# Projections over six pairs, their followers a pair later, and the second query block turned inside the output projection

## The diff under test

The projection's twelve parts stand two by two in pairs 0 to 5, where they stood four in pair 0 and two in each of pairs 1 to 4. What follows them moves: ScalarE copies the blocks in pairs 1, 3 and 5 (0, 2 and 4 before) and squares them in pairs 2, 4 and 6 (1, 3 and, at its end, 5 before); turn_k is in pair 4. The second query block is turned after the last weighing and not before it, and its score stands ahead of the last quarter of the output projection, where it stood ahead of the last three quarters. GpSimd copies the indices of the next tile in two steps, of sequences 0 to 2 at the tile's start and of sequence 3 at its end; it issues the gather of sequence 0 before the first rotation, and that of sequence 1 in two halves around the second rotation. The rounding of the next group's weights moves by up to a pair or two, and the start turns the third pair's keys after the second score.

```diff
@@ -196,10 +196,10 @@
         K_NEW = MISC[:, 0:GK * P]
 
 
-        HI_AT = ((6, 1), (6, 2), (6, 7), (7, 0), (7, 1), (7, 2), (0, 0), (0, 1), (0, 2), (0, 4))
-        LO_AT = ((6, 3), (6, 6), (6, 7), (7, 0), (7, 2), (7, 3), (0, 0), (0, 1), (0, 3), (0, 6))
-        L1_HI_AT = ((6, 1), (6, 4), (7, 0), (7, 1))
-        L1_LO_AT = ((6, 3), (6, 6), (7, 0), (7, 1))
+        HI_AT = ((6, 2), (6, 3), (6, 7), (7, 0), (7, 2), (7, 3), (0, 0), (0, 2), (0, 3), (0, 5))
+        LO_AT = ((6, 2), (6, 4), (6, 7), (7, 0), (7, 2), (7, 4), (0, 0), (0, 2), (0, 4), (0, 6))
+        L1_HI_AT = ((6, 2), (6, 3), (6, 7), (7, 0))
+        L1_LO_AT = ((6, 2), (6, 4), (6, 7), (7, 0))
         WO_FIRST = 2 * NBLK
 
         def half_parts(m):
@@ -488,9 +488,9 @@
             turn_q(0, 0)
             turn_keys(0, 1)
             score(0, 0)
-            turn_keys(0, 2)
             turn_q(0, 1)
             score(0, 1)
+            turn_keys(0, 2)
 
             def body(g, t, final):
                 i = g * TILES + t
@@ -499,8 +499,7 @@
                 last = final and end_of_group
                 wcount = g * HALVES + (HALVES if end_of_group else 0)
 
-                fill = [[(0, c) for c in range(KC)], [(1, 0), (1, 1)], [(1, 2), (1, 3)],
-                        [(2, 0), (2, 1)], [(2, 2), (2, 3)], [], [], []]
+                fill = [[(p // 2, 2 * (p % 2)), (p // 2, 2 * (p % 2) + 1)] for p in range(6)] + [[], []]
 
                 for p in range(PAIRS):
                     turn_probs(i, p)
@@ -514,20 +513,21 @@
                         score(i + 1, 0)
                     for k, c in fill[p] if not last else []:
                         proj(i + 1, k, (c, 1), wcount)
-                    if not last and p == 3:
+                    if not last and p == 4:
                         pe.wait_ge(sm["y_added"], CREDIT + i)
                         turn_k(i + 1)
                     if not last and p == 5:
                         turn_q(i + 1, 0)
                     if p == PAIRS - 1:
-                        if not last:
-                            turn_q(i + 1, 1)
                         project_out(i, 0, (0, REP // 2), g * HALVES + WO_FIRST + 2)
                     weigh(i, p)
                 if not last:
+                    turn_q(i + 1, 1)
+                project_out(i, 0, (REP // 2, REP // 2), g * HALVES + WO_FIRST + 2)
+                project_out(i, 1, (0, REP // 2), g * HALVES + WO_FIRST + 2)
+                if not last:
                     score(i + 1, 1)
-                project_out(i, 0, (REP // 2, REP // 2), g * HALVES + WO_FIRST + 2)
-                project_out(i, 1, (0, REP), g * HALVES + WO_FIRST + 2)
+                project_out(i, 1, (REP // 2, REP // 2), g * HALVES + WO_FIRST + 2)
 
             walk(pe, body)
 
@@ -740,9 +740,9 @@
             take_block(0, 2)
             square_block(0, 2)
             exponent(0, 0)
-            take_kT(0, 2)
             act.dma_start(y_dram[:, :], x[:, :]).then_inc(sm["y_init"], 16)
             take_qT(0, 1)
+            take_kT(0, 2)
             act.wait_ge(sm["v_zero"], 1)
             keep_v(0)
             exponent(0, 1)
@@ -756,12 +756,10 @@
                         take_kT(i, p + 3)
                     elif not last:
                         take_kT(i + 1, p + 3 - PAIRS)
-                    if not last and p in (1, 3):
-                        square_block(i + 1, p // 2)
-                    if not last and p == 3:
+                    if not last and p in (2, 4, 6):
+                        square_block(i + 1, (2, 4, 6).index(p))
+                    if not last and p == 4:
                         take_kT_new(i + 1)
-                    if not last and p in (5, 7):
-                        take_qT(i + 1, p // 6)
                     if p + 2 < PAIRS:
                         exponent(i, p + 2)
                     elif p + 2 == PAIRS and not last:
@@ -770,12 +768,13 @@
                         fill_slots(i, 1)
                     if not last and p == 5:
                         fill_slots(i + 1, 0)
-                    if not last and p in (0, 2, 4):
-                        take_block(i + 1, p // 2)
+                    if not last and p in (1, 3, 5):
+                        take_block(i + 1, (1, 3, 5).index(p))
+                    if not last and p == 5:
+                        take_qT(i + 1, 0)
                     take_o_hi(i, p)
-                    if not last and p == 5:
-                        square_block(i + 1, 2)
                     if not last and p == PAIRS - 1:
+                        take_qT(i + 1, 1)
                         keep_v(i + 1)
                         exponent(i + 1, 1)
                     if isinstance(t, int):
@@ -993,10 +992,10 @@
             dve.wait_ge(sm["sum_ready"], 3)
             dve.wait_ge(sm["pow_ready"], 3)
             scale_first(2)
-            rest_kT(0, 2)
             split_x(1)
             rest_qT(0, 1)
             minimum(0, 1)
+            rest_kT(0, 2)
 
             def body(g, t, final):
                 i = g * TILES + t
@@ -1012,23 +1011,26 @@
                         minimum(i, p + 2)
                     elif p + 2 == PAIRS and not last:
                         minimum(i + 1, 0)
-                    if not last and p == 6:
-                        mean_square(i + 1, 2)
                     if p + 3 < PAIRS:
                         rest_kT(i, p + 3)
                     elif not last:
                         rest_kT(i + 1, p + 3 - PAIRS)
                     if not last:
-                        if p in (1, 2, 4):
+                        if p in (1, 3):
                             rotate(i + 1, p // 2)
-                        if p == 3:
+                        if p == 4:
                             rest_kT_new(i + 1)
-                        if p in (1, 3):
-                            mean_square(i + 1, p // 2)
-                        if p in (5, 7):
-                            rest_qT(i + 1, p // 6)
+                        if p in (2, 4):
+                            mean_square(i + 1, p // 2 - 1)
+                        if p == 5:
+                            rest_qT(i + 1, 0)
                     take_o(i, p)
+                    if not last and p == 5:
+                        rotate(i + 1, 2)
+                    if not last and p == 6:
+                        mean_square(i + 1, 2)
                     if not last and p == PAIRS - 1:
+                        rest_qT(i + 1, 1)
                         minimum(i + 1, 1)
                     if fixed:
                         rest_weights(g, t, p, final)
@@ -1121,10 +1123,10 @@
                                          bass.IndirectOffsetOnAxis(ap=step_idx[:, b * LC + c:b * LC + c + 1], axis=0)
                                          ).then_inc(kv_in[b], 16)
 
-            def take_indices(t, nth):
+            def take_indices(t, b0, b1, nth):
 
                 pool.nop(nofuse=True)
-                G.tensor_copy(step_idx[:, :], row_base[:, bass.ds(t * (ROWS * LC), ROWS * LC)]
+                G.tensor_copy(step_idx[:, b0 * LC:b1 * LC], row_base[:, bass.ds(t * (ROWS * LC) + b0 * LC, (b1 - b0) * LC)]
                               ).then_inc(sm["step_idx_ready"], 1)
                 pool.wait_ge(sm["step_idx_ready"], nth)
                 pool.nop(nofuse=True)
@@ -1179,15 +1181,14 @@
                 G.tensor_scalar(row_base[q, :], pages_f[q, :].rearrange("p (a j) -> p a j", j=PPC)[:, :, j],
                                 float(PSIZE), in_page[q, 0:1], ALU.mult, ALU.add).then_inc(sm["idx_ready"], 1)
             pool.wait_ge(sm["idx_ready"], 1 + PPC)
-            take_indices(0, 1)
+            take_indices(0, 0, ROWS, 1)
             gather(0, 0, LC)
             G.memset(v_own[:, :, :], 0.0).then_inc(sm["v_zero"], 1)
             rotate_sum(0, 0)
             make_rstd(0, 1)
-            gather(1, 0, LC // 2)
+            gather(1, 0, LC)
             pool.wait_ge(sm["rot_ready"], 2)
             make_rstd(0, 2)
-            gather(1, LC // 2, LC // 2)
             gather(2, 0, LC)
             pool.wait_ge(sm["const_ready"], 2)
             make_table(1, 1)
@@ -1198,31 +1199,35 @@
                 last = final and fixed and t == TILES - 1
                 tn = 0 if fixed and t == TILES - 1 else t + 1
 
-                def next_values(b):
+                def next_values(b, first=0, n=LC):
                     pool.wait_ge(sm["pv_done"], CREDIT + i * PAIRS + b * GK + GK)
                     pool.nop(nofuse=True)
-                    gather(b, 0, LC)
+                    gather(b, first, n)
 
                 b = ROWS - 1
+                if not last:
+                    if fixed and t == TILES - 1:
+
+                        G.tensor_scalar(row_base[:, :], row_base[:, :], float(TOKENS_CACHED), 0.0, ALU.add, ALU.add
+                                        ).then_inc(sm["base_ready"], 1)
+                        pool.wait_ge(sm["base_ready"], g + 1)
+                    for row in range(b):
```

(17 more changed lines are left out.)

## The program it belongs to

```python
q = rope(rmsnorm(x @ Wq.T)); k = rope(rmsnorm(x @ Wk.T)); v = x @ Wv.T      # 32 query heads, 8 key heads, D = 128
kc = k_cache[block_table]; vc = v_cache[block_table]                          # 512 cached keys for each of 32 sequences
scores = q @ concat([kc, k]).T * SCALE                                        # masked by length, 32 new keys each
x = x + softmax(scores) @ concat([vc, v]) @ Wo.T
x = x + x @ W.T + 2 * lora(x)                                                 # top 2 of 8 experts, once at the end
```

## Where the time went without the edit

| what | value |
|---|---|
| time, median of 3 (lowest to highest) | 1397.46 us (1395.92 to 1397.71) |
| the profiled execution: its time, its span | 1395.63 us, 1393.8 us |
| PE busy | 1293.8 us (93%) |
| PEld / DVE / ACT / POOL busy | 1167.6 / 942.6 / 885.7 / 911.5 us |
| granted TensorE clock, mean | 0.991 |

### Profiler output for the unedited kernel

How to read it: one execution, slowest core, us unless ns; L and a number is a source line. 1 busy time by engine, 2 the same in 40 slices (tenths; PEclk the granted TensorE clock), 3 DMA queues, 4 the chain that set the end, 5 groups by cost and what they waited for, 6 DMA issues and landing times. The chain is left out here.

```text
span 1393.8 us, 29063 instructions
## 1 busy us (share of the span) xinstructions
PE 1293.8 (93%) x8896; PEld 1167.6 (84%) x8896; DVE 942.6 (68%) x2235; ACT 885.7 (64%) x2412; POOL 911.5 (65%) x1100
## 2 busy tenths in 40 slices
PE   4699999998899999999899999999999999999999
PEld 3688888987789888888888888888888889888887
DVE  7576766667686666667766667766757766666744
ACT  5466666666576666667656666666756666666640
POOL 6567766666866666676666776667667666666600
PEclk9799999999999999999999999999999999999999
DMA  6554444445555444544655543454555444444511
GB/s 211 199 178 139 122 144 144 136 144 185 154 164 169 131 150 133 152 137 150 194 154 167 152 139 118 138 150 146 173 177 170 140 145 140 140 144 137 153 61 61
DMA packets 73253, 207.13 MB, mean 149 GB/s; under 512 B 12177, under 2 KB 12465, under 8 KB 73009
## 3 DMA queue, kind: packets, MB, share of 16 engines
q0 software_dynamic: 40960, 134.25, 33.1%
q1 hardware_dynamic: 31392, 69.53, 15.0%
q10 hardware_dynamic: 816, 2.29, 0.4%
HBM read 195.77 MB, written 12.36 MB: 149 GB/s over the span
## 5 line engine op out<-in xcount | busy, mean ns | idle before, releaser
L1120 POOL DMA_INDIRECT kv_rows<-in_kv,step_idx x512 | 525.1, 1026 | 167.3 <-issue 136.0
L462 PEld LDWEIGHTS O<-pT,kv_rows 128*128 128x128 f32 x2048 | 261.2, 192 | 53.6 <-ACT pT L674 37.5
L462 PE MATMUL O<-pT,kv_rows 128*128 128x128 f32 x2048 | 275.2, 277 | 31.2 <-ACT pT L674 29.0
L687 ACT ACTIVATE soft<-soft,min_all 128x544 f32<-128x544 f32 x256 | 191.4, 748 | 146.4 <-DVE min_all L882 145.4
L674 ACT ACTIVATE pT<-PT 128x640 f32<-128x640 f32 x256 | 179.5, 701 | 120.5 <-PE PT L451 120.4
L181 PE MATMUL SX<-kT,qT_hi 128*128 128x288 f32 (+1 forms) x1024 | 225.4, 309 | 4.7 <-DVE qT_lo L916 4.7
L882 DVE CUSTOM_DVE_ANT_0 soft<-SX,mask 128x544 f32<-128x544 f32 x256 | 184.6, 721 | 64.0 <-PE SX L181 62.3
L1148 POOL TENSOR_TENSOR rope_u<-rope_u,rope_v 128x512 f32<-128x512 f32 (+1 forms) x94 | 104.3, 1109 | 169.2 <-DVE rope_v L863 167.6
L898 DVE TENSOR_TENSOR oT_lo<-O,oT_hi 128x128 fp32r<-128x128 f32 x256 | 73.9, 288 | 165.6 <-ACT oT_hi L681 165.6
L902 DVE TENSOR_TENSOR kT<-KT,kT 128x512 fp32r<-128x512 f32 x256 | 175.5, 685 | 14.1 <-ACT kT L646 13.7
L407 PE MATMUL KT<-ident,kv_rows 128*128 128x128 f32 x1024 | 157.5, 277 | 25.8 <-DMA kv_rows<-in_kv,step_idx 20.5
(11 more groups left out here) (206 smaller groups left out, 2460.7 us busy)
## 6 DMA issues: line engine op xcount, KB each, us to landing
mask<-mask_rows SPq DMA_DIRECT2D x64, 272.0 KB, 4.2
stage<-in_wqkv SPq DMA_DIRECT2D x22, 512.0 KB, 4.3
x_raw<-in_xT SPq DMA_DIRECT2D x32, 256.0 KB, 4.8
kv_rows<-in_kv,step_idx POOLq DMA_INDIRECT x512, 3.8
stage<-in_wo SPq DMA_DIRECT2D x16, 512.0 KB, 3.9
y_tile<-y_running SPq DMA_DIRECT2D x32, 256.0 KB, 4.4
y_running<-y_tile SPq DMA_DIRECT2D x31, 256.0 KB, 3.6
out<-kv_rows SPq DMA_DIRECT2D x8, 256.0 KB, 2.0
```

Of the source, the lines that this page charges most:

```text
L462: nc.tensor.matmul(O[:, 0:P], kv_rows[:, b, c, GK * D + h * D:GK * D + (h + 1) * D], pT[:, c * P:(c + 1) * P], start=c == 0, stop=False)
L687: nc.scalar.activation(probs[:, p % 2, 0:KEYS], scores[:, p % 2, :], ACT.Exp, bias=min_all[:, p:p + 1], scale=-1.0, accum_out=den[:, p:p + ...
L1120: G.indirect_dma_start(kv_rows[:, b, c, :], None, kv[:, :], bass.IndirectOffsetOnAxis(ap=step_idx[:, b * LC + c:b * LC + c + 1], axis=0)). ...
```

## Forecast, written ahead of the run

The prediction took TensorE to bound the kernel, busy 1293.8 of 1393.8 us. Its terms, 13 + 9 + 4 - 6 = 20 us gained, gave 1378 us, with a range from 1357 to 1402 us.

## Measured

Slower: a run takes 3.0% more time than it did.

| | before | changed |
|---|---|---|
| time, median (lowest to highest) | 1396.11 us (1394.53 to 1399.33), 10 runs | 1435.67 us (1433.85 to 1447.16), 9 runs |
| ratio, with its 95% interval | 1 | 1.0299 (1.0274 to 1.0325) |
| profiled execution: time, span | 1395.63 us, 1393.8 us | 1440.1 us, 1438.2 us |
| PE busy, and the rest of the span | 1293.8 us, 100.0 us | 1322.9 us, 115.3 us |

The change makes the kernel 3.0% slower. The page of the changed kernel begins as follows (engines with busy us and share of the span; then the granted clock of TensorE in 40 slices, in tenths).

A forecast was written before the change was run, and what follows sets the result against it.

The forecast's parts named there:

- TensorE's work stays, so the time moves only by its waits: Whole kernel: TensorE, busy 1293.8 of 1393.8 us, keeps all its work; time moves only by its waits and the start.
- The sum: Whole kernel: gains of 13, 9 and 4 us less a loss of 6 us make 20 us faster.
- ScalarE's squares: Second query block's squares move from pair 5 into pair 6, behind the copy of the probabilities that they delayed.
- The wait for the copied probabilities: Weighing, about 0.9 us in nearly each of 31 tiles: 0.5 us a tile left, 29 becomes 16, a gain of 13 us.
- the copy of the output: Pair 6: the moved squares delay it, and the first quarter of the output projection awaits it; no size of its own.
- The wait for gathers: 20.5 us, 8.3 once at the start; the other 12.2 mostly go as sequence 1's gather begins earlier: gain 9 us.
- the 4 us that the forecast gave the start: Start: the third pair's keys no longer stand ahead of the second query block, a gain of 4 us.
- The wait for the second query block: At the start: TensorE's wait of 8.5 us for this block stays.
- the loss for the first query block: ScalarE copies this block behind the exponential, just ahead of its score: 0.2 us a tile, a loss of 6 us.
- The way to a slower kernel that it named: Sequence 3's gather waits for sequence 2's; if pair 6's keys come 1 us late in each of 31 tiles, about 1409 us.
- the chance of 0.24 for slower: Whole kernel: chance given to a slower time, beside 0.68 for faster and 0.08 for no change.

## Looking back

### Why the prediction was wrong

**The main cause.** The change makes the kernel 39.6 us slower (1396.11 to 1435.67) because VectorE now rotates the second query block ahead of its normalisation of the last pair's probabilities, at a place where TensorE has no projection to fill the time. The normalisation starts 2.61 us after TensorE turned the probabilities of pair 6, where it started 1.30 us after that, and TensorE waits for it in each tile but the last, 1.04 us in an inner one and 33.1 us in all (2.8 before). Behind these waits its clock falls in some tiles. The end of the rotation also starts a GpSimd sum, beside which the normalisation takes 1.60 us and not 0.50. This alone is no new cost: before, it took 1.36 us beside the same sum, but was done 1.24 us before TensorE came for it. Two runs show that the loss needs both, the rotation in front and the sum beside: with three quarters of that rotation left out the changed kernel took 1401.13 us, with three quarters of that sum left out 1401.41 us, and in both the wait fell to about 8.5 us. The same cut of the rotation in the kernel before brought only 4.8 us. In the profiled executions the cut of the rotation takes 22.5 us off TensorE's idle time (115.3 to 92.8) and 18.6 us off its busy time (1322.9 to 1304.3).

**"TensorE's work stays, so the time moves only by its waits": the first step that failed.** The matmuls stayed, but their time did not: TensorE was busy for 29.1 us more. Where the clock has fallen to 1.2 GHz, an output-projection matmul takes 0.63 us and not 0.40. A fall costs 1.6 us (a tile of 41.90 us against 40.31), and 12 tiles of the profiled execution had one behind the waits for the probabilities, 19 us. Two more falls, against one in the kernel before, make it some 2 us more. In an inner tile without a fall TensorE is busy for 38.59 us against 38.38, which over 31 tiles is 6 us by estimate. What is left is not attributed. The Trainium skill (TensorE: Matmul & The Clock Gate, section on HAM oscillation) describes a kernel in which TensorE's waits between bursts of matmuls throttle its clock, every time round the loop. The trace agrees that the clock can fall behind waits: it is 0.57 over 966 to 970 us, behind waits of 1.04, 0.48 and 0.20 us. It does not fall every time here, but in 12 of 31 tiles.

**The sum left out a term: the step that turned its sign.** It looked at ScalarE's squares, which do move behind the copy that they delayed, and at the gathers. It did not follow the third follower of the second query block, the rotation, from pair 4, where two parts of the projection hid it, into VectorE's queue in front of pair 7's normalisation. That term, put at nothing, is 33.1 us of waiting (2.8 before), and the clock. Waits for split keys grew as well, by 18.1 us (22.8 less 4.7), and mostly stand right behind the wait for the probabilities. But they stay at 20.8 us in both runs that cut that wait, so they come behind a wait of 0.26 us as well, and the cuts gave back only 2.0 us of them.

**The terms that it had were right in direction, and most were too small.** The wait for the copied probabilities, put at about 0.9 us a tile (29.0 us in 38 times is 0.76 in the mean; 0.9 is the longest), was to fall from 29 to 16 us and fell to 0.8; the copy of the output, which the squares were to delay, cost 5.8 us in its place. Part of this gain only moved: TensorE now comes to the turning of pair 7 3.23 us after that of pair 6 and not 3.90 us, and so sooner to the wait for the normalisation. The wait for gathers was to lose 9 us in the tiles and with the start 13; it lost 20.0, of which 8.3 at the start, where a wait of 4.2 us for the second query block came instead. These two make the 4 us that the forecast gave the start. With shorter waits for the first query block there (4.7 us became 2.4) and 2.1 us less of busy time, the second tile's first query block is turned at 69.48 us instead of 77.74. The wait for the second query block was to stay at 8.5 us and is 0.9: the late turning, which the forecast gave no gain, was worth 6 us alone in the kernel before. Against these 56 us of waits gone, the loss for the first query block was put at 0.2 us in each of 31 tiles, 6 us. It is 10.0 us in 11 tiles, those with the rounding of weights and their neighbours.

**The way to a slower kernel that it named did not happen.** So the chance of 0.24 for slower, which rested on it, was no foresight of what came. The gather of sequence 3, which now waits for that of sequence 2, costs nothing: all waits for gathers together are 0.5 us. With GpSimd's old order put back, and the rest of the change left, they are 41.3 us and the kernel takes 1482.68 us.

**What contention adds.** The Trainium skill (GPSIMD Engine Reference, section Specifications) says that GpSimd shares its interfaces to SBUF with VectorE, and names contention with VectorE instructions in a 2-port mode or with two inputs from SBUF. The trace agrees that VectorE is held up: a sum of 1.26 us lengthens the normalisation by 1.10 us (1.60 less 0.50), one of 0.45 us by 0.29 us. In which mode the normalisation runs, no run shows.

**What stays open.** With either half of the chain cut the kernel is still 5 to 6 us above before (1401.13 against 1394.85, 1401.41 against 1396.30). In the run with the cut rotation the start is 7.5 us shorter and an inner tile takes 39.52 us (39.65 before), but the 14 tile intervals in which weights are rounded, and their neighbours, take 599.8 us in sum instead of 587.4. That kernel waits 12.5 us for the split first query block (4.7 before), 6.9 us for the split input (0.4) and 20.8 us for split keys (4.7). That these make the 12 us is argued from the waits and was not tried alone. Why the clock falls behind some of the like waits and not behind others was not tried either.

### What to carry to other kernels

When work is spread to even out one engine's load, follow each of its followers, on every engine, to the instruction that it will stand in front of there: the gap that counts is between that instruction and the engine that waits for it, in the pairs that have no fill. Look also at what a moved instruction releases on a neighbouring engine, and whether the two slow each other; a slowing that cost nothing while its result was ready early can begin to cost when that room is used up. The parts of such a change can need each other: turning the second query block late brings 6 us to the kernel before, while taking it out of the changed kernel costs 108 us (1543.69 against 1435.67), so a part is judged in the kernel that it will stand in.

### What the runs showed of the hardware

TensorE's granted clock was 0.57 over the 4 us behind three short waits of 1.04, 0.48 and 0.20 us, and in another tile with waits of the same length it was 1.00. In the changed kernel with the second query block turned early again, where a further wait of 2.6 us stood in each tile, the mean clock was 0.94 against 0.98. With the longest of these waits cut to about 0.25 us, by either edit, the inner tiles of the profiled executions show no fall, though the waits of 0.48 and 0.20 us stay.

VectorE's normalisation of 544 columns took 0.50 us with GpSimd idle, 0.79 us beside a GpSimd sum of 0.45 us and 1.60 us beside one of 1.26 us. It lost 0.29 of 0.45 us and 1.10 of 1.26 us, nearly the whole length of the long sum. Beside a GpSimd instruction on 4 columns that ran for 1.04 us (966.21) it took 0.50 us and lost nothing.
